# Negated row maxima turned by VectorE's block transpose instead of TensorE, with a new order of TensorE's units

## The edit

The unit "T" is gone from the order. VectorE, after it has written the three bf16 parts into a 32-column tile for each block of 128 queries (24 columns used, the rest zero), transposes that 128x64 tile itself. Its transpose turns each 32x32 block by itself, so the result has 32 queries in a row of each of four groups of partitions; eight transfers a step, in pieces of 64 bytes, put them into `q_op`, where six with pieces of 512 bytes did. There are two `nm_t` tiles now, used in turn. The `PLAN` is another order of the same units without T. In it the chunk's transposes and the router product (the first two "f") stand next to each other.

```diff
--- before.py
+++ after.py
@@ -67,7 +67,7 @@
 
 OP_DMAS = 2 * (len(PLACES) + 1)
 OUT_DMAS = 3
-MAX_DMAS = 6
+MAX_DMAS = 8
 PART_STORES = 4
 Q_STORES = 2 * len(Q_STORED)
 FIRST, LAST = -2, 4 * CHUNKS + 5
@@ -87,10 +87,10 @@
 
 
 PLAN = (
-    "PSVPVSPSkVPSVPSVPSVPSkSPVVPSkSPVVPSVPSVPSVPVSPSkSPVVSPSvPSVVPSTVVPSdPvSPVVPSvPSVVSPSVPVv",
-    "SSPVVPycPSVVSPyPcSPVVPSycSPVVPSVPSVPSVPSVPSVPSVPSVSPVSPycPSTVVPSVPSVPSVPSVPSfVPSVPSfSPSVV",
-    "PVSPVkSPSkPVVPkVPSVPSVPVPSVPSVPSVPSVPSfVPSVPSVPSVPSVPVSPSfffSSTffSPVdSVPSVPSVPSVPSVPSkSPVV",
-    "PSVPVSSPvqSPVVPSVPVSPSvPSVVPSvPSVVPSVPSVPSVPSvVPSSPVVPSVPSVPSVPSTVSPqSPVVPSVPSVPSVPSV",
+    "PSVPVSPSkVPSVPSVPSVPSkSPVVPSVPSVPSVPSVPSkSPVVPSkSSPVVPvSPVVSSPvSPVVPSdPVVSPSVVPvSPVSPVv",
+    "SPVVSPycSPycSPVVPSVPSVSPVVSPycPSVVSPycPSVPSVPSVPSVPSSPVVPSVPSVPSVPSVPSVPSVPSVPVSPSffSPVV",
+    "PSSVPVkPVVPkSPVSPVPkSPVVPSVPSVPSVPVPSVPSVPSfVPSVPSVPSVPSSPVVPSVPSVPSVVSPffSSfffSSPVVdkSSP",
+    "vSPVVPSvSPSvPSVVPSVPSVPSVPSVSPVSPVvqPSVPSVPSVPSVPSqPVVPSVPSVPSVPSVPSVPSVPSVPSVPSVPSV",
 )
 
 
@@ -127,9 +127,6 @@
             n = next(maxima)
             if 0 <= n < SUNITS * STEPS:
                 events.append(("S", n))
-        elif letter == "T":
-            if 0 <= s + 1 < STEPS:
-                events.append(("A", ("T", s + 1, 0)))
         elif letter == "k":
             if 0 < b + 2 < BATCH:
                 events.append(("A", ("K", b + 2, n)))
@@ -164,7 +161,7 @@
         events.insert(events.index(("S", 3 * i + 11)), ("A", ("V", 0, i)))
         events.insert(events.index(("S", 2 * i + 13)), ("A", ("K", 1, i)))
 
-    turn = [("A", ("V", 1, 0)), ("A", ("T", 0, 0))]
+    turn = [("A", ("V", 1, 0))]
     for i in range(S_TURN):
         turn += [("S", SUNITS + i), ("A", [("V", 1, 1), ("V", 1, 2), ("V", 1, 3), ("K", 2, 0)][i])]
     return events, turn
@@ -172,19 +169,17 @@
 
 def with_more_maxima(s, n, more):
 
-    turn, last = ("A", ("T", s + 1, 0)), SUNITS * (s + 2) - 1
     events, seen, due = [], 0, 0
     for kind, unit in ORDER[s]:
         if kind == "S":
             events.append(("S", n))
             n, seen = n + 1, seen + 1
             due += seen % (SUNITS // more) == 0 and seen // (SUNITS // more) <= more
-        elif (kind, unit) != turn:
+        else:
             events.append((kind, unit))
             if kind == "P" and due:
                 events.append(("S", n))
                 n, due = n + 1, due - 1
-    events.insert(events.index(("S", last)) + 5, turn)
     return events
 
 
@@ -343,8 +338,8 @@
         probs = sb("probs", [128, PB, 512])
         run_max = sb("run_max", [128, QTILES, 2, GP, RUNS + 1])
         neg_max = sb("neg_max", [128, QTILES, 2 * GP])
-        nm_parts = sb("nm_parts", [128, QTILES, 2, 3, GP], BF16)
-        nm_t, ident_b = sb("nm_t", [6 * GP, SEQ], BF16), sb("ident_b", [128, 128], BF16)
+        nm_parts = sb("nm_parts", [128, QTILES, 32], BF16)
+        nm_t, ident_b = [sb(f"nm_t{i}", [128, QTILES, 32], BF16) for i in range(2)], sb("ident_b", [128, 128], BF16)
         o_s = [sb(f"o_s{i}", [128, 512]) for i in range(2)]
         num, attn = sb("num", [128, SEQ]), sb("attn", [128, SEQ])
         den, den_all = sb("den", [128, 32]), sb("den_all", [128, SEQ])
@@ -444,11 +439,13 @@
 
         def move_maxima(engine, s, sides=range(2)):
 
-            engine.wait_ge(a_taken, a_done("T", s))
+            engine.wait_ge(nm_ready, s + 1)
             for side in sides:
-                for n in range(3):
-                    row, col = SIDE * side + ROWS + n, 3 * GP * side + GP * n
-                    engine.dma_start(q_op[s % 4][row:row + 1, :, :], nm_t[col:col + GP, :]).then_inc(m_in[s % 2], 16)
+                rows = q_op[s % 4][SIDE * side + ROWS:SIDE * side + MROWS, :, :]
+                for k in range(4):
+                    engine.dma_start(rows.rearrange("n p (t k q) -> n p t k q", t=QTILES, k=4)[:, :, :, k],
+                                     nm_t[s % 2][32 * k + 3 * GP * side:32 * k + 3 * GP * side + 3 * GP, :, :]
+                                     ).then_inc(m_in[s % 2], 16)
 
         def set_ones(engine, buffers):
 
@@ -730,6 +727,7 @@
             for i in range(2):
                 pool.memset(v_op[i][:, :, :, 16:32], 1.0).then_inc(v_ones, 1)
             pool.memset(hid_s[:, :], 1.0).then_inc(v_ones, 1)
+            pool.memset(nm_parts[:, :, :], 0.0).then_inc(v_ones, 1)
             inverse_root("q", 0)
             pool.wait_ge(q_chain, 4)
             for i in (2, 3):
@@ -801,10 +799,6 @@
                                                                                       t=t1 - t0, c=16), ACT.Copy)
                 elif kind == "AT":
                     op = act.activation(attn[:, :], bank[:, 0:SEQ], ACT.Copy)
-                elif kind == "T":
-                    if n > 0:
-                        act.wait_ge(m_in[(n - 1) % 2], 16 * MAX_DMAS * ((n - 1) // 2 + 1))
-                    op = act.activation(nm_t[:, :], bank[0:6 * GP, 0:SEQ], ACT.Copy)
                 elif kind in ("QT", "FT"):
                     op = act.activation(xn_t[kind[0].lower()][:, :], bank[:, :], ACT.Copy)
                 elif kind == "QP":
@@ -847,7 +841,7 @@
                         exponential(2 * unit + 1)
                     elif kind == "A":
                         aux_unit(*unit)
-                        if unit == ("T", 0, 0):
+                        if unit == ("V", 1, 0):
                             move_maxima(act, 0, [1])
                     elif kind == "V" and unit % 2 == 1 and unit // 2 % KTILES == KTILES - 1:
                         copy_outputs(unit // 2 // KTILES)
@@ -903,18 +897,11 @@
                         pe.wait_ge(kctx_in, 16 * n)
                     k0, n_keys = key_run(n, i)
                     last = pe.matmul(bank[:, 0:n_keys], wk_s[:, :], kctx[:, k0:k0 + n_keys], start=True, stop=True)
-                elif kind == "V":
+                else:
                     pe.wait_ge(vctx_in, 16 * (n + 1))
                     for t in range(*VRUN[i]):
                         last = pe.matmul(bank[0:KEYS[t], 128 * (t % 4):128 * (t % 4) + 128],
                                          vctx[:, 128 * t:128 * t + KEYS[t]], wv_s[:, :], start=True, stop=True)
-                else:
-                    pe.wait_ge(ident_cast, 1)
-                    pe.wait_ge(nm_ready, n + 1)
-                    for t in range(QTILES):
-                        last = pe.matmul(bank[0:6 * GP, 128 * t:128 * t + 128],
-                                         nm_parts[:, t].rearrange("q v n p -> q (v n p)"), ident_b[:, :],
-                                         start=True, stop=True)
                 last.then_inc(a_filled, 1)
 
             def b_slot(unit):
@@ -1249,21 +1236,27 @@
                                       AX.X, ALU.max).then_inc(b_taken, 1)
                 if i == SUNITS - 1:
                     dve.wait_ge(b_taken, done)
-                    if s > 0:
-                        dve.wait_ge(a_filled, a_done("T", s - 1))
                     dve.tensor_reduce(neg_max[:, :, :].rearrange("p t h -> p (t h)"),
                                       run_max[:, :, :, :, :].rearrange("q t v p c -> q (t v p) c"), AX.X,
                                       ALU.max, negate=True).then_inc(nm_seq, 1)
                     whole = neg_max[:, :, :].rearrange("q t (v p) -> q t v p", p=GP)
-                    parts = [nm_parts[:, :, :, part, :] for part in range(3)]
-                    dve.wait_ge(nm_seq, 4 * s + 1)
+                    heads = nm_parts[:, :, 0:6 * GP].rearrange("q t (v n p) -> q t v n p", v=2, n=3)
+                    parts = [heads[:, :, :, part, :] for part in range(3)]
+                    dve.wait_ge(nm_seq, 5 * s + 1)
                     dve.tensor_copy(parts[0], whole).then_inc(nm_seq, 1)
-                    dve.wait_ge(nm_seq, 4 * s + 2)
+                    dve.wait_ge(nm_seq, 5 * s + 2)
                     dve.tensor_tensor(whole, whole, parts[0], ALU.subtract).then_inc(nm_seq, 1)
-                    dve.wait_ge(nm_seq, 4 * s + 3)
+                    dve.wait_ge(nm_seq, 5 * s + 3)
                     dve.tensor_copy(parts[1], whole).then_inc(nm_seq, 1)
-                    dve.wait_ge(nm_seq, 4 * s + 4)
-                    dve.tensor_tensor(parts[2], whole, parts[1], ALU.subtract).then_inc(nm_ready, 1)
+                    dve.wait_ge(nm_seq, 5 * s + 4)
+                    dve.tensor_tensor(parts[2], whole, parts[1], ALU.subtract).then_inc(nm_seq, 1)
+                    dve.wait_ge(nm_seq, 5 * s + 5)
+                    if s == 0:
+                        dve.wait_ge(v_ones, 4)
+                    if s >= 2:
+                        dve.wait_ge(m_in[s % 2], 16 * MAX_DMAS * (s // 2))
+                    dve.transpose(nm_t[s % 2][:, :, :].rearrange("q t c -> q (t c)"),
+                                  nm_parts[:, :, :].rearrange("q t c -> q (t c)")).then_inc(nm_ready, 1)
 
             def split_first_queries():
```

## The program it belongs to

```python
def attention(v, k, q):                     # v = k = ctx_1024 (16, 1601, 128), q = layernorm(x) (16, 256, 128)
    qh, kh, vh = (split_heads(t @ w.T + b) for t, w, b in ...)   # 16 heads of 8
    logits = einsum('bhqd,bhkd->bhqk', qh, kh) / sqrt(8)
    attn = softmax(logits, axis=-1)
    return merge(einsum('bhqk,bhkd->bhqd', attn, vh)) @ dense_w.T + dense_b

def ffn(x):
    scores = sigmoid(x @ gate_W) * route_scale
    gate_full = weights of the two highest of 8 scores, divided by their sum, 0 elsewhere
    h = gelu(einsum('bsd,edh->bseh', x, W1) + b1)
    y = einsum('bseh,ehd->bsed', h, W2) + b2
    return einsum('bse,bsed->bsd', gate_full, y) + gelu(x @ Ws1 + bs1) @ Ws2 + bs2

x = x + tanh(g_xattn) * attention(ctx, ctx, layernorm(x))
x = x + tanh(g_ffn) * ffn(layernorm(x))
```

## The kernel as it stood

| what | value |
|---|---|
| time, median of 3 runs | 1249.7 us (1245.08 to 1250.98) |
| span of the profiled execution | 1248.6 us |
| TensorE matmul busy | 1183.8 us (95%) |
| VectorE busy | 1055.1 us (85%) |
| ScalarE busy | 1050.2 us (84%) |
| GpSimd busy | 351.0 us (28%) |
| transfers, share of 16 engines | 46.3% |
| chain that ended last | TensorE 78%, VectorE 11%, issue 5%, ScalarE 4% |

### One profiled run, no edit

The page is one execution under the profiler, slowest core; times in us unless marked ns, Lnnn a source line. Parts: engine busy times, 40 slices in busy tenths (PEclk is TensorE's granted clock), DMA queues, the critical chain, the costliest instruction groups (busy, mean ns, idle before and its releaser), DMA issues.

```text
span 1248.6 us, 31172 instructions
## 1 busy us (share of the span) xinstructions
PE 1183.8 (95%) x12116; PEld 456.4 (37%) x12116; DVE 1055.1 (85%) x1346; ACT 1050.2 (84%) x1964; POOL 351.0 (28%) x359
## 2 busy tenths in 40 slices
PE   3888999989999999999999999999999999999988
PEld 1422333333434333343334433343333433343325
DVE  6898889989888998989898898989889898989503
ACT  1178879899998999989998899989999899988983
POOL 3461331505252143504324052521425032010100
PEclk7799989999999999999999999999999999999999
DMA  7795337463554545552564635545465535430100
GB/s 174 190 185 122 90 63 160 82 138 89 123 133 80 119 103 114 138 106 81 118 137 89 137 90 133 127 88 123 87 136 116 111 93 117 99 63 19 43 1 18
DMA packets 65573, 132.15 MB, mean 106 GB/s; under 512 B 13713, under 2 KB 40666, under 8 KB 62450
## 3 DMA queue, kind: packets, MB, share of 16 engines
q1 hardware_dynamic: 64494, 129.41, 46.3%
q10 hardware_dynamic: 932, 0.75, 0.2%
HBM read 86.58 MB, written 42.84 MB: 104 GB/s over the span
## 4 chain that ended last, share of the span: by engine, by line
PE 78%; DVE 11%; issue 5%; ACT 4%; DMA 1%; SPq 1%; POOL 0%; ACTq 0%; POOLq 0%; DVEq 0%
PE o_ps L1062 31%; PE a_ps L1044 18%; PE b_ps L1026 14%; DVE run_max L1244 8%; PE a_ps L909 5%; PE a_ps L905 3%; ACT probs L773 2%; PE b_ps L1003 2%; PE a_ps L898 2%; ACT L788 1%; PE b_ps L932 1%; PE a_ps L880 1%; PE a_ps L877 1%; PE a_ps L889 1%; ACT hid L822 1%
## 5 line engine op out<-in xcount | busy, mean ns | idle before, releaser
L773 ACT ACTIVATE probs<-a_ps 128x512 f32<-128x512 f32 (+1 forms) x1664 | 901.9, 595 | 107.5 <-PE a_ps L1044 93.0
L1244 DVE TENSOR_REDUCE run_max<-b_ps 128x2 f32<-128x1024 f32 x767 | 896.6, 1217 | 97.3 <-PE b_ps L1026 89.5
L1062 PE MATMUL o_ps<-probs,v_op 128*32 128x256 f32 (+1 forms) x5368 | 502.0, 445 | 1.3 <-ACT probs L773 0.6
L1044 PE MATMUL a_ps<-q_op,k_op 51*128 51x256 bf16 (+1 forms) x3328 | 326.9, 275 | 20.6 <-ACT probs L773 16.8
L1026 PE MATMUL b_ps<-k_op,q_op 48*128 48x512 bf16 x2046 | 313.7, 338 | 19.7 <-DVE run_max L1244 15.9
L1044 PEld LDWEIGHTS a_ps<-q_op,k_op 51*128 51x128 bf16 (+1 forms) x3328 | 107.7, 96 | 348.2 <-ACT probs L773 305.1
L1062 PEld LDWEIGHTS o_ps<-probs,v_op 128*32 128x32 f32 x5368 | 107.2, 108 | 184.0 <-issue 111.5
L1026 PEld LDWEIGHTS b_ps<-k_op,q_op 48*128 48x128 bf16 x2046 | 86.6, 94 | 139.5 <-DVE run_max L1244 82.1
L666 POOL TENSOR_TENSOR k_parts<-k_t,one 128x400 bf16<-128x400 f32 (+1 forms) x60 | 51.4, 856 | 241.1 <-ACT k_t L794 211.6
L677 POOL TENSOR_TENSOR rstd_q<-rstd_q,minus_half 128x4 f32<-128x4 f32 x8 | 8.7, 1083 | 271.8 <-DVE rstd_q L1141 271.8
L905 PE MATMUL a_ps<-kctx,wk_s 128*128 128x400 f32 (+3 forms) x128 | 61.7, 565 | 6.6 <-DMA bk_s<-bk 5.2
(11 more groups left out here) (131 smaller groups left out, 594.2 us busy)
## 6 DMA issues: line engine op xcount, KB each, us to landing
k_op<-k_dram SPq DMA_DIRECT2D x62, 400.2 KB, 6.5
k_dram<-k_parts SPq DMA_DIRECT2D x30, 600.4 KB, 6.4
vctx<-ctx_t SPq DMA_DIRECT2D x16, 800.5 KB, 4.4
k_op<-k_dram SPq DMA_DIRECT2D x62, 200.1 KB, 6.8
kctx<-ctx_t SPq DMA_DIRECT2D x15, 800.5 KB, 4.8
o_dram<-o_s SPq DMA_DIRECT2D x30, 256.0 KB, 2.1
g_all<-g_dram SPq DMA_DIRECT2D x14, 512.0 KB, 5.8
k_dram<-k_parts SPq DMA_DIRECT2D x30, 200.1 KB, 5.8
```

The source lines that it names most:

```text
L773: act.activation(probs[0:keys, unit % PB, :], a_ps[at % AB][0:keys, :], ACT.Exp, scale=SCALE).then_inc(a_taken, 1)
L1044: last = pe.matmul(a_ps[(at + side) % AB][0:KEYS[t], SEQ * a:SEQ * a + SEQ], k_op[buf][rows, slot, 128 * t:128 * t + KEYS[t]], q_op[buf][r ...
L1062: last = pe.matmul(o_ps[32 * j:32 * j + 32, cols], v_op[s // 2 % 2][0:KEYS[t], t, GP * (s % 2) + j, :], probs[0:KEYS[t], unit % PB, cols], ...
L1244: dve.tensor_reduce(run_max[:, t, :, p, c:c + 1].rearrange("q v o -> q (v o)"), slot[:, :, :], AX.X, ALU.max).then_inc(b_taken, 1)
```

## On the chip

The kernel now needs 1.3% more time.

| | before | after |
|---|---|---|
| median | 1250.3 us (1245.1 to 1251.5, 4 runs) | 1267.3 us (1265.8 to 1269.6, 4 runs) |
| ratio, with its 95% interval | | 1.0133 (1.0108 to 1.0159) |
| span of the profiled execution | 1248.6 us | 1265.5 us |
| TensorE's idle time in it | 64.8 us | 81.3 us |

What follows compares the result with a forecast made beforehand. The prediction took TensorE to bound the kernel (1183.8 of 1248.6 us busy), VectorE next. Its terms, -14 - 2 + 3 + 4, were summed as -9 us, giving 1240.5 us, range 1229 to 1254.

Steps and rivals of the forecast that it cites:

- 14 us of products: On TensorE: 64 products with the identity at 219 ns removed, counted as 14.0 us saved.
- 2 us of idle time: TensorE's 14.6 us idle before the removed products: only 2 us counted as saved, the wait reappearing at the next unit.
- 3 us more for VectorE: VectorE's added transposes, one in each of 32 steps, about 0.22 us each, 7 us; 3 us reach the end.
- more and smaller transfers at no cost: Six to eight transfers a step, 64-byte pieces instead of 512: TensorE waited only 0.3 us; they start many units ahead.
- some 4 us for the router product: Router product straight behind the transposes whose copy it needs: a copy of about 0.6 us in 8 chunks, some 4 us.
- The case for a slower kernel: New order pairs row scores more often; each of 32 steps gains a 1.0 us VectorE wait: 1273 us; slower: 0.16.

## Review

### Why the prediction was wrong

The prediction said 9 us faster: 14 us of products and 2 us of idle time taken off TensorE, 3 us more for VectorE, more and smaller transfers at no cost, and some 4 us for the router product that now stands straight behind the transposes of its chunk. The kernel became 17 us slower, ratio 1.0133 (1.0108 to 1.0159).

Two terms failed, each by more than the 9 us of the sum. The order was priced at 4 us and cost 17.6 us. The products taken out were priced at 14 us and freed about 2.6 us (an estimate, worked out below). With either one put right alone, the sum would have been slower and not faster: 2.4 us with the products right, 4.6 us with the order right.

**The main cause is the second of the four lines of the new order**, and for some 13 of the 17.6 us the placing of the feed-forward front (the chunk's transposes and the router product) at the line's end. With only that line put back as it was, and everything else of the change left in, the kernel took 1249.7 us for the changed kernel's 1267.3 us and the 1251.2 us of the kernel before on the same chip (ratio to before 0.9989, 0.9967 to 1.0011). The line cost in three ways. Below, a step is the time from one step's first "P" product to the next one's; each of the four lines of the order is used in every fourth step.

1. *The router product waits for the copy of its own input: 9.7 of the 17.6 us.* The two units stand next to each other. This is the place in the changed kernel, step 21 (start us, us, what, idle time before it):

```profile
871.07 0.65 PE L871 MATMUL a_ps<-ident,xn_f 128*128 128x128 f32 x4
871.89 0.59 ACT L803 ACTIVATE xn_t_f<-a_ps 128x512 f32<-128x512 f32 x1
...
872.62 1.03 PE L883 MATMUL a_ps<-gate_s,xn_t_f 128*128 128x8 f32 x8 [0.90 <-ACT xn_t_f L803]
```

   TensorE stands still for 0.90 us, and ScalarE, after it has made the copy, has no scores to work on either. With the transposes moved four places ahead and nothing else changed the kernel took 1257.6 us. I had forecast this wait as the copy's 0.6 us and 4 us in all. The term was the right one and less than half the size: the waits alone sum to 6.5 us (seven of 0.90 us, and one of 0.2 us that was there before), and a standstill of 0.9 us can be followed by a fall of the clock, which comes on top. In the changed kernel that happened at 575 us, 0.8 us after this wait (us, busy time and count of the five engines, PEclk, DMA share, GB/s):

```profile
561.00:575.00 14.00, 12.74 (x163) 5.00 (x159) 13.60 (x18) 12.83 (x24) 0.00 (x0) 1.00 0.54 117
575.00:579.00 4.00, 4.00 (x27) 1.43 (x26) 1.23 (x1) 1.34 (x4) 0.00 (x0) 0.57 0.12 45
```

   A share of 0.57 in a window of 4 us means that the clock was at its lower level of 1.2 GHz for 3.4 us and at 2.4 GHz for the rest. The step in which it fell took 37.41 us, its undisturbed likes 36.02 us. The other fall in the middle of the changed kernel, at 623 us, came 2.1 us after a wait of 0.85 us for the maxima's transfers. With the new order and TensorE still doing the turning the clock fell five times between 278 and 1170 us, each time 1.5 to 2.2 us after the router product's wait.

2. *The router's steps on VectorE fall beside GpSimd's work: 3 to 6 us.* They start one row unit later than before (a row unit is one "S" of the order: scores whose row maxima VectorE takes). In the changed kernel VectorE and GpSimd then run, in the same 4 us:

```profile
882.41 1.14 DVE L1185 TENSOR_TENSOR ties<-score 128x256 f32<-128x256 f32 x1
883.58 1.37 DVE L1188 TENSOR_TENSOR ties<-ties,earlier 128x256 f32<-128x256 f32 x1
```

```profile
882.23 1.04 POOL L685 TENSOR_TENSOR xn_q<-xn_q,rstd_q 128x512 f32<-128x512 f32 x1
883.41 1.26 POOL L693 TENSOR_TENSOR x_s<-x_s,bd_s 128x512 f32<-128x512 f32 x1
```

   Each of the two is 0.42 us long in the kernel whose order has two row units behind the router product, where they run beside another GpSimd instruction, of four elements a partition:

```profile
865.71 0.42 DVE L1185 TENSOR_TENSOR ties<-score 128x256 f32<-128x256 f32 x1
866.16 0.42 DVE L1188 TENSOR_TENSOR ties<-ties,earlier 128x256 f32<-128x256 f32 x1
```

```profile
865.87 1.12 POOL L674 TENSOR_TENSOR rstd_q<-rstd_q,minus_half 128x4 f32<-128x4 f32 x1 [42.70 <-DVE rstd_q L1128]
```

   In the changed kernel each ends about 0.3 us after the GpSimd instruction beside it, as if it had waited for it. While they last VectorE takes no maxima, and TensorE waits for a bank. The Trainium skill, page "SBUF — State Buffer", section "SBUF: two separate sides", describes this: a VectorE instruction with two inputs in SBUF and a GpSimd instruction that reads SBUF take a shared port pair in turn, each for its whole length, and the other is blocked. The changed kernel agrees, 1.37 us for 0.42, and each end 0.3 us behind GpSimd's. The 1.12 us instruction on four elements does not: it reads SBUF too, and both steps took 0.42 us beside it. Here the measurement decides, and not every pair is slow. Delaying only these steps by one row unit, in a kernel that took 1249.7 us, made it 1255.4 us, 5.7 us more. In the changed kernel, with the transposes already moved ahead, moving the router product one row unit forward (and the transposes with it) took the time from 1257.6 to 1254.4 us and the step of the third line from 41.46 to 40.63 us. The prediction had nothing on this: it priced the moved units by their own durations and not by what follows from them on another engine.

3. *What is left, about 5 us,* is the difference between 1254.4 us, with both units earlier but the row units spaced as in the new line, and 1249.7 us with the old line. The step of the second line stayed 0.77 us longer than with the old line, 6 us over 8 chunks. Which of its differences does it (the runs of row units beside the feed-forward outputs, or the exact places of the two units) was not separated. Moved and measured in this sequence the three are 9.7, 3.2 and 4.7 us, 17.6 in all.

**The 14 us of TensorE's products were counted by their duration.** With VectorE's turning alone, in the old order, the kernel took 1249.3 us, ratio 0.9988 (0.9965 to 1.0011): no gain. A product of 128 columns has a duration of 219 ns in the rows, but in the trace before the second of the two starts 0.07 us after the first (850.64 and 850.71 us), with value products started in between. The stretch from the row scores in front to the score product behind was 1.39 us with the two and 1.31 us without, and TensorE's busy time over the whole kernel was 1183.2 us without the 64 products for 1183.8 us with them. So they cost 0.08 us at this place, and by an estimate from it 2.6 us in 32 steps, for which 14.0 us had been put in the sum. The Trainium skill, page "TensorE: Matmul & The Clock Gate", section "Step-by-step: what each phase is for", has the same: the time between products in a stream is that of the columns, because one drains while the next fills. By that page 128 columns at 2.4 GHz are 53 ns, an estimate. The trace agrees in kind: the two starts are 0.07 us apart, far less than the duration. A sign was on the page from the first: 3328 score products at a mean of 275 ns are 915 us, and the page counts them busy for 326.9 us.

**The 2 us of idle time came near the measured figure by luck.** The prediction took 14.6 us of idle time before the turning's products as TensorE's and kept 2 us of it. 13.1 of the 14.6 us stood before their weight loads, which overlap other products (us in total, times, longest, kernel before):

```profile
PEld a_ps L915 <- issue: 5.6, 16, 1.1
PEld a_ps L915 <- ACT probs L773: 3.8, 10, 0.8
PEld a_ps L915 <- ACT hid L822: 3.7, 7, 1.1
```

The products themselves waited 1.5 us:

```profile
PE a_ps L915 <- DVE nm_parts L1266: 0.8, 1, 0.8
PE a_ps L915 <- ACT probs L773: 0.4, 1, 0.4
PE a_ps L915 <- ACT hid L822: 0.3, 1, 0.3
```

**VectorE's added work was right in size.** The transpose takes 245 ns, 7.9 us in all, for a forecast of 7. Of the 3 us that were to reach the end, the kernel with the turning alone shows some in one of the four lines: 0.23 us of waiting for VectorE a step, about 2 us in eight such steps. That kernel's total shows none of it.

**The transfers were not free.** The prediction took from the wait of 0.3 us before that eight in place of six cost nothing, as they start many units ahead. In most steps that held. In every step eight take 6.1 us to issue, where six took 3.8 us. In the step with the router's gates they stand behind two large transfers, as the six did, and there the extra 2.3 us show: with the turning alone the scores waited five times, 3.5 us in all, the longest time 1.67 us, and that wait was again followed by 3.4 us at the lower clock. In the changed kernel these waits come to 1.6 us, and one of 0.85 us was followed by such a fall.

**The case for a slower kernel was stated, but with the wrong mechanism.** It had each of 32 steps wait once more for VectorE, 32 us. What came was 32 more such waits, 65 for 33, but of 0.5 us on average, 15.6 us in total. Most of them cost nothing: with the second line as before, TensorE still waited 26.7 us in 54 such waits, and the kernel took 1249.7 us, as long as the kernel before.

### What to carry to other kernels

Price an instruction that is taken out of a stream of products by how far the next start moves, not by its duration: look at the starts of its neighbours. Read the idle time of TensorE's products apart from that of its weight loads. Do not take a longer list of waits for a loss before a run has shown it: 10.8 us more of waiting for VectorE left the time of one kernel here where it was. In a kernel whose engines follow one common order, look for a unit that reads a copy of the unit just in front of it, and keep a few units of other work between them; four places were worth 9.7 us here. And when a unit moves, follow the work that hangs on it on other engines, since steps that fall beside another engine's work can take longer: here 0.42 us became 1.37 us.

### What the runs showed of the hardware

- VectorE's second `ties` instruction, with two inputs in SBUF, took 1.37 us beside GpSimd's `x_s` (1.26 us) and 0.42 us beside GpSimd's `rstd_q` of four elements a partition (1.12 us).
- In mid-kernel TensorE's clock fell to 1.2 GHz for 3.4 us, and for 10.2 and 17.1 us once each, 0.8 to 2.4 us after standstills of 0.85 to 1.67 us; one such fall cost its step 1.4 us. A standstill of 0.90 us at the router product occurred in seven of the eight chunks of the changed kernel, and only one was followed by a fall. What decides which was not tried.
- VectorE's transpose of 128x64 bf16 elements took 245 ns. A transfer of 12 partitions in pieces of 64 bytes took 707 ns to issue on SyncE's queue, eight in a row 6.1 us; of the old ones, of 4 partitions in pieces of 512 bytes, 573 ns, and six in a row 3.8 us.
